# Router logits in two groups, and shared-expert blocks given to other slots, in the drain of a perceiver block

## The diff under test

The second product block of the shared expert moves from slot (8, 3) to (8, 2). The silu and the VectorE product of block 4 each move one slot later. The logits of tiles 0 to 6 stood together behind the down projections of slot (9, 2); tiles 0, 1, 2 now stand in (8, 3) behind that slot's product block, and tiles 3 to 6 in (9, 1) behind block 5. Tile 7's place, all shapes and all sums stay.

```diff
-        PRODUCTS = {(TT, 2): (0,), (TT, 3): (1, 2), (TT + 1, 0): (3, 4), (TT + 1, 1): (5,), (TT + 1, 3): (NB,)}
+        PRODUCTS = {(TT, 2): (0, 1), (TT, 3): (2,), (TT + 1, 0): (3, 4), (TT + 1, 1): (5,), (TT + 1, 3): (NB,)}
         DOWNS = {(TT + 1, 2): (0, 1, 2)}
-        SILUS = {(TT, 2): (0,), (TT, 3): (1, 2), (TT + 1, 0): (3, 4), (TT + 1, 1): (5,)}
-        HIDDEN = {(TT, 3): (0,), (TT + 1, 0): (1, 2), (TT + 1, 1): (3, 4), (TT + 1, 2): (5,)}
+        LOGITS = {(TT, 3): (0, 1, 2), (TT + 1, 1): (3, 4, 5, 6)}
+        SILUS = {(TT, 2): (0,), (TT, 3): (1, 2), (TT + 1, 0): (3,), (TT + 1, 1): (4, 5)}
+        HIDDEN = {(TT, 3): (0,), (TT + 1, 0): (1, 2), (TT + 1, 1): (3,), (TT + 1, 2): (4, 5)}
@@
                     shared_products(n)
                 for t in of_slot(DOWNS, g, r):
                     shared_down(t)
-                if is_int(g, TT + 1) and r == 2:
+                if is_int(g, TT) and r == 3:
                     pe.wait_ge(y_evac, B * HG)
-                    for t in range(TT - 1):
-                        tile_logits(t)
+                for t in of_slot(LOGITS, g, r):
+                    tile_logits(t)
```

## The computation

```python
x = x + xattn(layernorm(x), ctx)      # 32 batches, 16 heads
x = x + ssm(layernorm(x))             # scan over time, 16 states
# the last layer, on w = layernorm(x), 1024 tokens of 512:
logits = w @ gate_w                   # 512 x 8
top_v, top_i = top_k(logits, 2)
combine = scatter(softmax(top_v), top_i)
expert_out = sum over e of combine[:, e] * (silu(w @ Wg[e]) * (w @ Wu[e])) @ Wd[e]
shared = (silu(w @ Sg) * (w @ Su)) @ Sd   # 512 x 704, 704 x 512
x = x + expert_out + shared
```

## Baseline

| what | value |
|---|---|
| median of 3 runs | 1396.36 us |
| profiled execution, its own time | 1395.87 us |
| its span | 1394.1 us |
| mean granted TensorE clock | 0.959 of full |
| busy in the span: PE, DVE, ACT | 89%, 67%, 52% |
| the chain that ended last: PE, DVE, ACT | 83%, 8%, 3% |
| first shared product block starts | 738.70 us |
| last turn of a scanned tile (L1424) | 826.31 us |
| logits of tile 7 (L1449) start | 833.27 us |
| expert loop's first matmul on the chain (L1553) | 904.29 us |

### One profiled run, no edit

One profiled execution on the slowest core, in us unless ns is written; L12 is line 12 of the kernel. 1 busy time (PEld: TensorE's weight loads), 2 busy tenths in 40 slices (PEclk: granted clock), 3 DMA queues, 4 the chain that ended last, 5 costly groups with the idle time before them and its releaser, 6 DMA issues.

```text
span 1394.1 us, 20259 instructions
## 1 busy us (share of the span) xinstructions
PE 1244.0 (89%) x6638; PEld 977.6 (70%) x6639; DVE 931.7 (67%) x1407; ACT 722.7 (52%) x1736; POOL 92.6 (7%) x143
## 2 busy tenths in 40 slices
PE   2899998989899998989927799999999999999980
PEld 1377776867776686777724365698988989999870
DVE  7232349999898999989798853345456554566663
ACT  1255558667676766767654601244445344455550
POOL 5000000000000000000000004000000000000004
PEclk9999999999999999999957989999999999999995
DMA  6021021211202020120131006325466645566736
GB/s 224 3 53 27 17 88 28 87 27 38 64 15 87 26 82 21 34 76 5 61 125 61 0 0 214 112 91 156 157 185 181 193 141 164 179 185 212 231 113 199
DMA packets 153819, 138.16 MB, mean 99 GB/s; under 512 B 25138, under 2 KB 126820, under 8 KB 151588
## 3 DMA queue, kind: packets, MB, share of 16 engines
q1 hardware_dynamic: 150148, 125.22, 28.7%
q0 software_dynamic: 3616, 12.23, 2.6%
HBM read 122.54 MB, written 12.78 MB: 97 GB/s over the span
## 4 chain that ended last, share of the span: by engine, by line
PE 83%; DVE 8%; ACT 3%; issue 3%; POOL 2%; DMA 1%; DVEq 0%; POOLq 0%; ACTq 0%; SPq 0%
PE K L1372 12%; PE K L1380 11%; PE T L1553 10%; PE K L1553 10%; PE S L1561 8%; PE S L1390 4%; PE S L1443 3%; PE Y L1417 3%; PE T L1434 3%; PE K L1434 3%; PE R L1486 2%; PE K L1326 2%; PE Y L1561 2%; PE T L1358 2%; PE Y L1418 2%
## 5 line engine op out<-in xcount | busy, mean ns | idle before, releaser
L1024 DVE TENSOR_TENSOR w_part<-ffn,w_part 128x1536 fp32r<-128x1536 f32 x91 | 159.8, 1756 | 91.1 <-ACT w_part L1276 90.6
L1372 PE MATMUL K<-work 128*128 128x257 f32 x768 | 179.2, 390 | 0.0
L1380 PE MATMUL K<-work 128*128 128x512 f32 x384 | 170.0, 592 | 0.0
L1165 ACT ACTIVATE work<-work 128x124 f32<-128x124 f32 x512 | 157.8, 391 | 16.6 <-DVE work L804 11.1
L1372 PEld LDWEIGHTS K<-work 128*128 128x128 f32 x768 | 146.1, 196 | 24.2 <-ACT work L1128 3.4
L1553 PE MATMUL T<-xgT,w_part 128*128 128x256 f32 (+1 forms) x1056 | 155.8, 297 | 3.3 <-DVE xgT L1030 3.3
L1553 PEld LDWEIGHTS T<-xgT,w_part 128*128 128x128 f32 x1056 | 148.5, 189 | 14.5 <-issue 6.1
L1553 PE MATMUL K<-xgT,w_part 128*128 128x256 f32 (+1 forms) x1056 | 155.1, 296 | 0.0
L1276 ACT CAST w_part<-ffn 128x1536 fp32r<-128x1536 f32 x91 | 134.1, 1476 | 27.6 <-PE Y L1561 27.3
L1553 PEld LDWEIGHTS K<-xgT,w_part 128*128 128x128 f32 x1056 | 145.8, 190 | 0.0
L804 DVE TENSOR_TENSOR_SCAN work<-work 128x2048 f32<-128x2048 f32 x32 | 141.3, 4417 | 0.9 <-ACT work L1165 0.3
(11 more groups left out here) (189 smaller groups left out, 1781.0 us busy)
## 6 DMA issues: line engine op xcount, KB each, us to landing
ffn<-in_L_ffn_Wg SPq DMA_DIRECT2D x91, 256.0 KB, 2.9
ffn<-in_L_ffn_Wu SPq DMA_DIRECT2D x91, 256.0 KB, 3.2
ffn<-in_L_ffn_Wd SPq DMA_DIRECT2D x91, 256.0 KB, 3.7
work<-bc_scratch SPq DMA_DIRECT2D x16, 1024.0 KB, 4.7
work<-in_ctx SPq DMA_DIRECT2D x32, 384.0 KB, 3.4
ffn<-slot_rows SPq DMA_DIRECT2D x9, 768.0 KB, 4.7
slot_outs<-y_out SPq DMA_DIRECT2D x8, 512.0 KB, 3.4
x_sb<-in_x SPq DMA_DIRECT2D x2, 1024.0 KB, 6.8
```

Of the source, the lines that this page charges most:

```text
L1024: dve.tensor_tensor(w_part[:, c % WS, 1, :, :], w_raw[:, c % WS, :, :], w_part[:, c % WS, 0, :, :], ALU.subtract).then_inc(w_low, 1)
L1165: act.activation(later(decay[:, n, :]), later(dt[:, m, :]), ACT.Exp, scale=A_sb[:, m, n:n + 1]).then_inc(decay_ready, 1)
L1372: ins = mm(KV[m % 2][:, 0:N], k_w_sb[:, c, m * P:(m + 1) * P], ctxT[:, p, c, 0:N], start=(c == 0), stop=(c == CB - 1))
L1380: ins = mm(KV[n % 2][:, :], ctxT[:, p, c, n * P:(n + 1) * P], v_w_sb[:, c, :], start=(c == 0), stop=(c == CB - 1))
```

## Expected

The prediction took the drain's path to the last tile's turn, with two waits on it, as the bound. 14.9 us for the turn and 1.3 for clock, summed to 16, less 1, gave 1396.4 - 15 = 1381.4 us, range 1377.5 to 1387.

## On the chip

Run time went down by 1.2%.

The changed kernel takes 1379.97 us (median of 4 runs, 1379.18 to 1380.54) against 1396.99 us for the kernel before beside it (4 runs, 1395.51 to 1397.79). The ratio is 0.9879, 95% interval 0.9862 to 0.9896: about 17 us faster. The profiled execution of the changed kernel took 1379.18 us, its span is 1377.4 us, its mean granted clock 0.966.

What follows compares the result with a forecast made beforehand.

Steps and rivals of the forecast that it cites:

- two waits in series: Drain, about 739 to 834 us: VectorE stalls 4.89 us for block 2's silu; later its result waits 9.96 us for TensorE.
- Block 1 in TensorE's idle time: Ahead of the turn at 752.50: block 1 takes about 6.9 us, filling 6.77 us of idle time; block 2 ends near 760.
- VectorE's lead and the downs: After the stalls vanish: VectorE runs about 5.5 us ahead and the down projections start near 792.3 instead of 797.95.
- The last turn: End of the drain: with the logits moved into gaps, it waits for VectorE and comes at about 811.8 instead of 827.
- The 9.96 us: Drain's last steps: VectorE's result at 817.48 waited this long for TensorE, busy with seven logits tiles for 9.59 us.
- 14.9 us earlier: Last turn: the gain claimed for its coming at about 811.8 instead of 827.
- full clock behind the turn: Block 6 behind the last turn: dense downs ahead instead of logits let it run at full clock, worth about 1.3 us.
- low clock behind the logits groups: Behind the two moved logits groups: low clock, for which 1 us of the 16 us gain was taken back.
- The slower side: Blocks 3, 4 and 5 all at half speed behind logits groups: 20.7 us lost against 16 gained, 1401 us; slower 0.03.
- the later slot of block 4's silu: Table shift of silu 4 in the drain: takes away a smaller VectorE stall of 0.7 us.

## Afterwards

### Why the prediction was right

**The main cause.** The drain was held by two waits in series, and the change removed both. First, VectorE, which walks the last scan blocks without slack, stalled 4.89 us for the silu of shared block 2 and 0.74 us for that of block 4; both stalls are 0 in the changed trace, and the down projections start 5.80 us earlier, counted from block 0. Second, VectorE had the last scanned tile's result at 817.48 us, and TensorE turned it only at 826.31, since seven tiles of router logits (9.59 us) stood ahead of the turn: 8.83 us, of which 0.06 are left. This makes 8.8 of the 9.36 us by which the stretch from downs to turn is shorter; the other 0.6 is VectorE's shorter wait for the second down tile (0.27 us, 0.86 before). The stretch from turn to expert loop is 1.72 us shorter, since it begins at a granted clock of 1.00 in place of 0.50 (its first eight wide matmuls take 1.89 us, 3.23 before). The sum is 16.88 us, and the medians differ by 17.0. With the block moves alone the kernel took 1390.86 us and with the logits moved alone 1389.95, against 1396.60 before.

**Block 1 in TensorE's idle time.** I said that it would take some 6.9 us and end as the turn is released at 752.5, so that the turn loses nothing. It ran from 745.81 to about 752.7. The turn started 13.81 us after block 0, and 13.80 before the change. This held.

**VectorE's lead and the downs.** I forecast a lead of 5.5 us from the two stalls, and the downs near 792.3. The stalls add up to 5.63 us, and the downs started at 792.39. This held.

**The last turn.** I put it near 811.8, released by VectorE. It came at 811.39, released by VectorE's last sum, 0.60 us after TensorE had been free. Two readings behind the forecast were loose. The 9.96 us are VectorE's idle time up to its next instruction; the result itself waited 8.83 us. And "14.9 us earlier" does not follow from 811.8, which lies 14.5 us ahead of the 826.31 of the kernel before and 15.2 ahead of the 827 that I wrote. The measured 14.92 matches it in part by luck.

**The clock, the term that was mis-sized.** I gave 1.3 us to full clock behind the turn and took back 1 us for low clock behind the logits groups. The first measured 1.72 us. The second hardly showed on the path. Ahead of the downs, the first half of block 3 ran 5.17 us in place of 3.60, and the second logits group came at 788.20 and not near 786; it was through 0.45 us before VectorE released the downs, so this cost nothing, but by little. In the first ten microseconds of the downs the clock was 0.77 and 0.89, and all that it can have cost is VectorE's wait of 0.27 us for the second down tile. Before the change TensorE idled 7.01 us ahead of the downs, the clock was 0.58 and 0.74 there, and that wait was 0.86 us. So the loss of 1 us did not come, and that wait shrank by 0.6 us instead. The sum came 1.9 us short: 15 us against 16.88 from block 0 to the loop. Of this, 1 us is what I took back, 0.4 the clock behind the turn, 0.3 the turn itself, and 0.2 that I summed 14.9 and 1.3 to 16.

**The slower side.** The way to a slower kernel was that each logits group halves the clock and blocks 3, 4 and 5 all run slow, 20.7 us lost. Only one half of block 3 was slow, by 1.57 us. The logits group alone does not do this: with only the logits moved, the same half followed the same group, and a turn, without idle time between and took 3.60 us. An idle time alone does: with only the blocks moved, there were no logits ahead of it but 5.07 us of idle, and it took 5.20 us. In the changed kernel both stand ahead of it, the group and 2.45 us of idle; no run has that idle without the group, so their shares stay open.

**What I had too small.** I put the later slot of block 4's silu at 0.7 us, the stall of the kernel before. That is right for the sum, but not what the shift is worth inside this change: the first logits group pushes the products back, and with block 4 left in its old slots VectorE stalled 2.88 us and the kernel took 1384.14 us in place of 1379.97, 3.35 us more from block 0 to the loop. The gains of the two halves alone, 6.41 and 7.53 us, make 13.94 and not 16.88 mostly for the same reason: without the new slots for the blocks, the logits made the stretch ahead of the downs 2.6 us longer. With all seven tiles in one gap instead of two the kernel took 1384.42 us.

### What to carry to other kernels

Where engines wait in turn for each other, follow the chain of instructions that the end hangs on and ask of each filler whether it stands ahead of something that chain waits for: 9.6 us of work with no hurry stood in front of a turn that all the rest hung on. Fill idle time of the engine that is ahead, in pieces that fit each gap, and give the follow-up work on the chain's own engine a later slot in the same edit: a filler of 2.7 us brought a new stall of 2.9 us where that was left out. Count from a common event ahead of the change and cut the path in legs; the starts of block 0 lay up to 2.5 us apart between traces, as much as some of the effects.

### What the runs showed of the hardware

TensorE's granted clock fell to 0.50 (1.2 GHz) in the kernel before while its rows show it busy all the time: the window of 815 to 820 us stands at 0.97 and that of 820 to 825 us at 0.50, both with 5.00 us busy, and in the second it ran only logits matmuls of 8 columns each. The 56 of them took 9.59 us (171 ns each). In the changed kernel, groups of 24 and 32 that began at full clock (2.4 GHz) took 2.74 and 3.74 us (114 and 117 ns each). Short groups are no sure way to that: with only the logits moved, the group of 32 took 4.96 us (155 ns each), and the clock was 0.54 in the window of 795 to 800 us that holds its end. And the 56 in one group ahead of the downs took 8.11 us (145 ns each). So what these matmuls cost hung on how much of the group the low clock reached, and that the changed kernel's second group escaped it is in part luck. The Trainium skill, "TensorE: Matmul & The Clock Gate", Part 1, says that the array's clock is throttled by default and that activity releases it, and names a half and a full level as the states of this gate. The traces agree with the two levels, 0.50 and 1.00 (I read the values between as windows with a change in them); that the clock also falls while the rows show no idle time is this case's measurement.

A table switch on ScalarE took its load of 1.28 us and 0.04 us more. In the changed kernel:

```profile
778.59 4.73 ACT L1166 ACTIVATE work<-work 128x124 f32<-128x124 f32 x16 [2.26 <-DVE work L805]
783.34 1.28 ACT L1094 ACT_TABLE_LOAD   x1
784.64 0.60 ACT L1151 ACTIVATE shared<-T 128x512 f32<-128x512 f32 x1
```

The exponentials end at 783.32 and the silu starts at 784.64, so the whole switch is 1.32 us. The Trainium skill, "ScalarE: Activation LUTs", section "What ACT_TABLE_LOAD costs", has some 1.28 us for the load, with which the trace agrees, and a drain of about 1.38 us beside it, which these rows do not show; here the measurement decides.
